# The experts' second bias as three bf16 parts instead of one fp32 row

## The edit

The second bias of all experts, one row of 1024 fp32 values, is split into three bf16 parts on GpSimd by two casts and two subtractions, once for each layer: in the first attention stage after step 8 of its loop, and in the second after the last norm root. In each tile three bf16 products of one row with a row of ones add the parts in PSUM, in place of one fp32 product.

```diff
--- before.py
+++ after.py
@@ -81,6 +81,8 @@
         w1 = sb("w1", [P, E, W1])
         w2 = sb("w2", [P, E, FC, D])
         b2 = sb("b2", [1, E, D])
+        b2_rest = sb("b2_rest", [1, E, D])
+        b2_parts = sb("b2_parts", [1, 3, E, D], BF16)
         rt = sb("rt", [P, 2, E])
         gb = sb("gb", [1, E])
         wsm = sb("wsm", [P, 3, P])
@@ -118,6 +120,18 @@
             eng.dma_start(b2[:], b2_d.rearrange("(o e) d -> o e d", o=1)).then_inc(s_w[layer], 16)
 
         EXPERT_LOADS = 16 * (3 + E)
+        s_parts = [sem("b2_split0"), sem("b2_split1")]
+
+        def split_bias(pool, layer):
+
+            pool.wait_ge(s_w[layer], EXPERT_LOADS)
+            pool.tensor_copy(b2_parts[:, 0], b2[:]).then_inc(s_parts[layer], 1)
+            pool.wait_ge(s_parts[layer], 1)
+            pool.tensor_tensor(b2_rest[:], b2[:], b2_parts[:, 0], ALU.subtract).then_inc(s_parts[layer], 1)
+            pool.wait_ge(s_parts[layer], 2)
+            pool.tensor_copy(b2_parts[:, 1], b2_rest[:]).then_inc(s_parts[layer], 1)
+            pool.wait_ge(s_parts[layer], 3)
+            pool.tensor_tensor(b2_parts[:, 2], b2_rest[:], b2_parts[:, 1], ALU.subtract).then_inc(s_parts[layer], 1)
 
         class Norm:
 
@@ -442,6 +456,8 @@
                         for c in groups_due(i, 4):
                             if c < ALONE:
                                 alone.root(pool, c)
+                        if i == 8:
+                            split_bias(pool, 0)
 
                 @block.tensor
                 def _(pe):
@@ -766,7 +782,9 @@
                         if later(t, 2):
                             pe.wait_ge(s_pre, t - 1)
                         dst_y = psum[:, 6 + par, 0:D]
-                        pe.matmul(dst_y, ones_f[:], b2[0:1, bass.ds(e, 1), :], start=True, stop=False)
+                        for part in range(3):
+                            pe.matmul(dst_y, ones_b[0:1, :], b2_parts[0:1, part, bass.ds(e, 1), :],
+                                      start=(part == 0), stop=False)
                         pe.wait_ge(s_ra, t + 1)
                         pe.wait_ge(s_rb, t + 1)
                         for c in range(FC):
@@ -1419,6 +1437,7 @@
                     def _(pool):
                         for c in range(GROUPS):
                             norm.root(pool, c)
+                        split_bias(pool, 1)
 
         attend0()
         experts(0, x2_d)
```

## What the kernel has to compute

```python
logits = xf @ gate_w.T + gate_b
top1 = jnp.argmax(logits, axis=-1)
out = jnp.zeros_like(xf)
for e in range(n_experts):                 # 8 experts, D = 128, hidden 512
    h = jax.nn.relu(xf @ w1[e].T + b1[e])
    y = h @ w2[e].T + b2[e]                # b2 is the second bias
    out = out + jnp.where((top1 == e)[:, None], y, 0)
...
x = _layernorm(x + out)                    # 2048 tokens of 128 values, fp32
```

## The kernel as it stood

| what | us |
|---|---|
| three timed runs | 705.8, 707.48, 707.65 |
| median | 707.48 |
| profiled execution, its own time | 706.74 |
| span of its trace | 704.9 |
| TensorE busy | 588.0 (83%) |
| TensorE weight loads | 405.5 (58%) |
| VectorE busy | 404.6 (57%) |
| ScalarE busy | 275.3 (39%) |
| GpSimd busy | 333.3 (47%) |

### One profiled run, no edit

The page is one execution under the profiler, slowest core; times in us unless marked ns, Lnnn a source line. Parts: engine busy times, 40 slices in busy tenths (PEclk is TensorE's granted clock), DMA queues, the critical chain, the costliest instruction groups (busy, mean ns, idle before and its releaser), DMA issues. The chain is left out here.

```text
span 704.9 us, 14274 instructions
## 1 busy us (share of the span) xinstructions
PE 588.0 (83%) x5599; PEld 405.5 (58%) x5599; DVE 404.6 (57%) x1244; ACT 275.3 (39%) x509; POOL 333.3 (47%) x176
## 2 busy tenths in 40 slices
PE   5978669858568999999999999999999339729994
PEld 4667658734224556655565555555656139728884
DVE  1788657626466666666666666565630007645764
ACT  2444146525012444444444445344446200016662
POOL 0011057610000680956929479393886911115774
PEclk9989769979567999999999999999999758758998
DMA  9901121127800021021210302101001018101110
GB/s 230 266 17 31 45 53 50 41 66 203 214 1 1 1 56 40 2 65 32 60 35 2 93 3 60 35 2 35 1 2 35 0 38 267 31 7 30 40 36 12
DMA packets 41703, 39.48 MB, mean 56 GB/s; under 512 B 8462, under 2 KB 32410, under 8 KB 41638
## 3 DMA queue, kind: packets, MB, share of 16 engines
q1 hardware_dynamic: 38420, 33.55, 18.2%
q0 software_dynamic: 2496, 4.14, 2.2%
q10 hardware_dynamic: 722, 0.89, 0.4%
HBM read 29.12 MB, written 10.43 MB: 56 GB/s over the span
## 5 line engine op out<-in xcount | busy, mean ns | idle before, releaser
L1315 DVE TENSOR_REDUCE a_halves<-psum 128x1 f32<-128x512 f32 (+3 forms) x256 | 143.4, 586 | 36.5 <-PE psum L1189 34.2
L1189 PE MATMUL psum<-a_lat,a_q 128*128 128x512 f16 (+3 forms) x384 | 127.6, 348 | 24.9 <-DVE a_halves L1315 10.4
L1355 POOL TENSOR_TENSOR in_room<-in_room,w 128x3584 f32<-128x3584 f32 (+3 forms) x16 | 72.6, 4537 | 127.0 <-ACT w L1294 126.4
L1227 PE MATMUL psum<-a_q,a_lat 128*128 128x512 f16 (+3 forms) x384 | 122.3, 332 | 2.7 <-DVE a_least_t L1324 1.9
L1231 PE MATMUL psum<-a_least_t,a_sel 128*128 128x128 bf16 x1152 | 123.7, 222 | 0.0
L1231 PEld LDWEIGHTS psum<-a_least_t,a_sel 128*128 128x128 bf16 x1152 | 95.6, 99 | 36.1 <-issue 2.7
L1294 ACT ACTIVATE w<-psum 128x1024 f32<-128x1024 f32 x64 | 65.3, 1024 | 93.1 <-PE psum L1235 80.6
L1315 DVE TENSOR_REDUCE a_least<-psum 128x1 f32<-128x128 f32 (+3 forms) x128 | 62.0, 489 | 58.7 <-PE psum L1192 58.6
L1189 PEld LDWEIGHTS psum<-a_lat,a_q 128*128 128x128 f16 x384 | 37.9, 99 | 81.3 <-DVE a_halves L1315 34.1
L699 POOL DMA_INDIRECT row_bufs<-rows,f_idx_in x39 | 40.3, 1034 | 53.8 <-DVE f_idx_in L873 44.7
L1355 POOL TENSOR_TENSOR w<-w 128x3584 f32<-128x3584 f32 (+1 forms) x8 | 36.4, 4544 | 53.7 <-ACT w L1294 53.3
(11 more groups left out here) (168 smaller groups left out, 1078.7 us busy)
## 6 DMA issues: line engine op xcount, KB each, us to landing
a_q<-q_parts SPq DMA_DIRECT2D x32, 256.0 KB, 5.2
a_rden_all<-recips SPq DMA_DIRECT2D x32, 128.0 KB, 2.8
w<-in_w1a SPq DMA_DIRECT2D x1, 2048.0 KB
w<-in_w2a SPq DMA_DIRECT2D x8, 256.0 KB
q_parts<-a_qh SPq DMA_DIRECT2D x4, 512.0 KB, 7.8
q_parts<-a_ql SPq DMA_DIRECT2D x4, 512.0 KB, 7.8
w<-in_w1b SPq DMA_DIRECT2D x1, 2048.0 KB
w<-in_w2b SPq DMA_DIRECT2D x8, 256.0 KB
```

Of the source, the lines that this page charges most:

```text
L1189: mm = pe.matmul(dst_s, q[:, n % NB, h, i * P:(i + 1) * P], lat[:, cols:cols + wd], start=True, stop=not done)
L1227: pe.matmul(dst_s, lat[:, keys + j * P:keys + (j + 1) * P], q[:, n % NB, h, lo:lo + k], start=True, stop=False)
L1315: dve.tensor_reduce(dst_m, psum[:, at % 2, 0:wd], AX.X, ALU.max, negate=True).then_inc(s_taken, 1)
L1355: pool.tensor_tensor(base, base, home(n, g)[:, :, at:at + S - j * P], ALU.add).then_inc(s_sum, 1)
```

## Forecast, written ahead of the run

The prediction took GpSimd to bound both expert stages. Ten tiles gaining 0.15 us each gave 1.5 us, the split cost nothing, so 707.5 - 1.5 = 706.0 us, perhaps a little less: 705.9 us, range 704.4 to 707.7.

## Measured

Change in run time: +1.4%.

The changed kernel takes 716.91 us (median of 6 runs, 715.64 to 718.60) beside 706.64 us for the kernel before (6 runs, 704.31 to 710.01): a ratio of 1.0144 with a 95% interval from 1.0118 to 1.0170. It is 1.4% slower, where no change beyond 0.3% or a small gain was forecast. The profiled execution took 717.18 us, with a span of 715.4 us beside 704.9.

The account below looks back on a forecast made before the run.

Parts of the forecast that it names:

- That the expert stages are set by GpSimd: Both expert stages: GpSimd needs 2.69 us a tile, TensorE 2.51 us, so a faster TensorE gains nothing in most tiles.
- The price of the products: Each expert tile: three bf16 products cost about 0.2 to 0.3 us against 0.41 us for fp32, gaining 0.1 to 0.2.
- ten tiles: Two head and three tail tiles in each of two expert stages, gaining 0.15 us each, 1.5 us in all.
- three tiles: Tail of each expert stage, behind the last gather: three tiles where the gain counts, at 0.15 us each.
- The price of the split on GpSimd: Two copies of 1.03 us, two subtractions of 2.34 us and four gaps of 0.3 us: some 8 us.
- That it fits into GpSimd's wait: First attention stage: the split of some 8 us falls into a GpSimd wait of 8.76 us.
- That the split moves nothing the end waits for: Both attention stages: neither split delays the end, unless VectorE slows beside it, for which nothing was taken off.
- The term put at 0: Both splits: VectorE slowing beside GpSimd's split, named as a condition, with nothing taken off for it.
- The way to a slower time that was named: One-row products cost 0.6 us for three, ten tiles lose 0.2 each, split delays norm root 2 us: 710 us; slower 0.07.

## Looking back

### Why the prediction was wrong

The main cause of the measured outcome: while GpSimd splits the bias, it keeps VectorE from finishing operations of its own, and at both places VectorE is on the path that sets the end. With the split alone, and the fp32 product put back, the kernel took 718.42 us; with the three products alone and no split it took 705.68 us, beside 705.74 us for the kernel before. In the trace of the changed kernel VectorE's operations beside the first split are longer by 5.15 us and those beside the second by 4.57 us, 9.72 us in all. Of these, 4.57 + 4.58 = 9.15 us are still there at the last norm root of the first attention stage and at the first gather of the second expert stage, of a measured 716.91 - 706.64 = 10.27 us.

- **That the expert stages are set by GpSimd: right.** It was said that a faster TensorE would only wait longer. TensorE's pace went from 2.51 to 2.36 us a tile, and GpSimd's stayed at 2.66 us: from the eighth gather to the last, the first expert stage takes 21.22 to 21.25 us and the second 39.80 to 39.90 us in all six kernels traced, with the fp32 product (21.23 and 21.24 us; 39.82 and 39.81 us) or the bf16 ones. That the whole first expert stage took 50.63 us where it took 50.64 is luck and proves nothing.
- **The price of the products: right.** Three one-row bf16 products were put at 0.2 to 0.3 us in place of 0.41 us. They take 0.27 us, a gain of 0.14 us a tile. The 1.5 us that ten tiles were to give is not shown by the times: the products alone came to a ratio of 0.9990 with an interval from 0.9964 to 1.0015, which holds both no gain and 1.5 us (0.21%). The traces, one for each kernel, show a gain at the tails, and more than the 0.42 us that three tiles are worth: from the last gather to the last scatter of the first expert stage 10.56 to 10.94 us in the four kernels with the bf16 products, 12.01 and 11.78 us in the two with the fp32 one. At the head, from the first gather to the eighth, they show some 0.15 us (17.24 to 17.26 us instead of 17.40) in the three kernels without the whole split in its place, but 18.74 and 19.05 us in the two with it. In these two TensorE's clock rose to 2.4 GHz between 12 and 14 us after the first gather, and in the other four between 6 and 10 us. Why it rose later is open.
- **The price of the split on GpSimd: somewhat high, 8 us put and 6.5 us measured** from 44.96 us to the end at 51.46 us, since the gaps between its operations were under 0.1 us and not 0.3, and the subtractions 2.11 us and not 2.34. That it fits into GpSimd's wait was right too: the next norm root found GpSimd idle for 7.46 us after the split.
- **That the split moves nothing the end waits for: the step that failed.** The prediction looked for room in GpSimd's own idle time and named the other condition, that VectorE might slow beside it, and then took off nothing for it. It should have looked at what VectorE does in those microseconds. In the first attention stage it was tallying the chosen experts, a row of small operations ahead of the row maximum that the next softmax block waits for; TensorE idled 9.09 us instead of 3.95. In the second it was at the last but one tally and the norm ahead of the first gather, some 20 us of work in which VectorE and TensorE alternate without slack. The term put at 0 measured 9.72 us in VectorE's operations, and 9.15 us at the marks behind them.
- **The way to a slower time that was named: wrong.** It had three one-row products at 0.6 us and a norm root held back by GpSimd's own work. The products took 0.27 us, and the root came late only because VectorE, which feeds it, was late.

How long VectorE is held depends on how long one instruction of GpSimd is. With each of the four operations cut into eight, the split took longer on GpSimd, but the kernel took 707.83 us (ratio 1.0024, interval 0.9993 to 1.0055), and from the norm root ahead of the second split to the first gather behind it 0.82 us were lost instead of 4.58. With both splits moved to the start of the kernel, where VectorE had only copies out of PSUM beside them, it took 705.35 us, with operations of the same length.

Not settled: the changed kernel lost another 1.2 us in the second attention stage, where no code changed. From the last scatter of the first expert stage to the last scaling on GpSimd the two kernels with the fp32 product take 435.95 and 435.88 us, and the four with the bf16 ones 436.96 to 437.15 us. The traces show the place. The first product of that stage waits for rows that SyncE loads from memory. It starts 2.94 us (before) and 2.80 us (split alone) after the first of these loads is issued, but 4.83 us in the changed kernel and 4.31, 4.47 and 4.00 us in the other three with the bf16 products. Why the rows come later there is open; it could be why the products alone gained nothing that the times show, but no run isolates it.

### What to carry to other kernels

Work put into an engine's idle time has to be checked against what the other engines do in the same microseconds, GpSimd's elementwise work against VectorE's above all: an operation on GpSimd of 2.1 us made one on VectorE of 0.16 us last 1.84 us, with one partition in use. If such work must run beside VectorE, cut it into short instructions or, better, put it where VectorE has nothing on the path. In a trace, look for operations that are longer than their kind and end with an operation of the other engine, since no idle time shows it.

### What the runs showed of the hardware

- The hold doesn't depend on how much VectorE has to do: 128x4 values waited 1.68 us. It struck fp32 operations with two inputs (`full`, `low`, `hit`, `pick`), a cast of 128x32 values and `tensor_scalar` operations with one input, in bf16 and in fp32. It spared `tensor_reduce` (0.22 us in both), copies out of PSUM (0.19 us inside the first cast of the second split, 0.29 us inside a subtraction of the early one), and an operation with two inputs that started together with GpSimd's (`cand`, 0.19 us).
- GpSimd needs nearly as long for one partition as for many: 1.03 us for a cast of 1x1024 values from fp32 to bf16 and for a copy of 128x1024 bf16 values, 2.11 us and 2.34 us for 1x1024 and 128x1024 fp32 values in an operation with two inputs.
- GpSimd is hardly held up in turn by VectorE's short operations: the split's operations took 1.03 and 2.11 us beside a waiting VectorE (2.17 and 2.18 us for the subtractions of the second split), and 1.03 and 2.11 us with an idle one.
- Short instructions cost GpSimd more in all: eight of 128 values took 1.95 us where one cast of 1024 took 1.03, and 3.11 us where one subtraction took 2.11.
